# Second layer's scores: adding relations and summing heads for four steps at once

**Trace summary.** The page is one execution under the profiler, slowest core; times in us unless marked ns, Lnnn a source line. Parts: engine busy times, 40 slices in busy tenths (PEclk is TensorE's granted clock), DMA queues, the critical chain, the costliest instruction groups (busy, mean ns, idle before and its releaser), DMA issues. The chain is left out here.

```text
span 5259.0 us, 71021 instructions
## 1 busy us (share of the span) xinstructions
PE 4051.7 (77%) x18769; PEld 3020.6 (57%) x18769; DVE 2955.1 (56%) x7078; ACT 2117.2 (40%) x5005; POOL 2644.6 (50%) x2715
## 2 busy tenths in 40 slices
PE   1599996868976777749859668777599998888774
PEld 1357775756854544426648545555277765577663
DVE  5526546731037788867771366787522225688853
ACT  0356553543223433439733244443333334344221
POOL 1377775511204666749835367775200005777544
PEclk9799998988987867669969889888699999999877
DMA  5344446830125999948432344444100003333434
GB/s 171 117 154 153 156 153 201 253 125 17 37 66 152 322 313 305 306 139 257 142 110 72 100 122 127 128 128 94 50 1 0 0 2 113 102 102 101 106 107 127
DMA packets 449549, 687.84 MB, mean 131 GB/s; under 512 B 70658, under 2 KB 329992, under 8 KB 448801
## 3 DMA queue, kind: packets, MB, share of 16 engines
q0 software_dynamic: 115872, 335.54, 21.4%
q1 hardware_dynamic: 312355, 326.77, 20.1%
q10 hardware_dynamic: 20978, 21.42, 1.3%
HBM read 484.46 MB, written 199.87 MB: 130 GB/s over the span
## 5 line engine op out<-in xcount | busy, mean ns | idle before, releaser
L684 POOL DMA_INDIRECT m_rows<-support,edge x440 | 446.4, 1015 | 766.5 <-POOLq L129 632.6
L3978 POOL DMA_INDIRECT g_sp_rows<-h,src_at x440 | 444.2, 1010 | 143.5 <-issue 104.5
L2075 POOL DMA_INDIRECT messages<-m_rows,place_at x440 | 429.6, 976 | 157.9 <-issue 86.8
L3309 POOL DMA_INDIRECT g_sc_rows<-keyval,src_at x399 | 386.3, 968 | 170.3 <-issue 89.4
L3328 PE MATMUL g_sc_pair<-g1q_parts,g_sc_near 125*128 x1320 | 292.2, 344 | 121.7 <-DVE g_sc_rows L3367 95.2
L4027 PE MATMUL g_sp_bank<-g_sp_rows,g_sp_same 128*125 128x264 f32 x880 | 283.5, 435 | 107.7 <-DVE g_total L4176 104.8
L1102 ACT ACTIVATE f_hid<-f_h,f_shift,f_scale 128x375 f32<-128x375 f32 (+1 forms) x320 | 195.4, 611 | 291.5 <-PE f_h L1039 286.0
L1243 DVE SCALAR_TENSOR_TENSOR x<-f_y,f_comb,x 125x256 f32 x200 | 96.7, 483 | 381.3 <-PE f_y L1060 381.2
L705 PE MATMUL m_half<-m_rows,m_marks 128*125 128x256 f32 x880 | 231.9, 400 | 61.5 <-ACT m_marks L711 29.2
L743 DVE TENSOR_TENSOR g_total<-g_total,m_half 125x256 f32 x440 | 184.7, 420 | 123.0 <-PE m_half L705 99.6
L809 PE MATMUL g_sums_bank<-g_sums_rows,g_sums_marks 128*125 128x256 f32 x880 | 205.5, 390 | 60.3 <-ACT g_sums_marks L800 60.0
(11 more groups left out here) (771 smaller groups left out, 10619.6 us busy)
## 6 DMA issues: line engine op xcount, KB each, us to landing
g_sums_rows<-messages SPq DMA_DIRECT2D x110, 520.0 KB, 4.0
kept<-g_sc_rows SPq DMA_DIRECT2D x399, 128.0 KB
g_sp_rows<-kept SPq DMA_DIRECT2D x399, 128.0 KB
answer_rows<-zero ACTq DMA_DIRECT2D x1, 14592.0 KB, 64.6
m_local_in<-local_rows SPq DMA_DIRECT2D x55, 252.0 KB
near_rows<-m_near SPq DMA_DIRECT2D x55, 252.0 KB
g_sp_near<-near_rows SPq DMA_DIRECT2D x55, 252.0 KB
g_sc_near<-near_rows SPq DMA_DIRECT2D x55, 250.0 KB
```

What stands on the lines that cost most here:

```text
L684: nc.gpsimd.indirect_dma_start(self.rows[:, k, :], None, self.table, bass.IndirectOffsetOnAxis(ap=core.far_at[:, s:s + 1], axis=0)).then_i ...
L2075: nc.gpsimd.indirect_dma_start(core.messages, bass.IndirectOffsetOnAxis(ap=core.place_at[:, s:s + 1], axis=0), self.rows[:, k, :], None).t ...
L3309: nc.gpsimd.indirect_dma_start(rows[:, k, :], None, table, bass.IndirectOffsetOnAxis(ap=core.src_at[:, s:s + 1], axis=0)).then_inc(gathere ...
L3978: nc.gpsimd.indirect_dma_start(self.rows[:, k, :], None, self.table, bass.IndirectOffsetOnAxis(ap=core.src_at[:, s:s + 1], axis=0)).then_i ...
```

**Old kernel.**

| what | measured |
|---|---|
| median of the timed runs | 5260.08 us |
| span of the profiled execution | 5259.0 us |
| the stage of the change in it | about 1640 to 2260 us |
| in that stage: TensorE, VectorE, ScalarE, GpSimd busy | 458.85, 519.93, 226.60, 416.85 us of 620 |
| granted TensorE clock, seven stretches of the stage | 0.54 to 0.87 of full speed |
| busy share of the DMA engines, 1700 to 2260 us | 0.91 to 0.98 |
| GpSimd waiting for VectorE's sums (L3371) | 59.1 us before L3309, 15.2 us before L3307 |
| TensorE waiting for VectorE's products (L3367) | 95.2 us |

**Computes.**

```python
# query, keys: [nodes, 4, 64]; rel_w: [64, 64]; for every edge e and head h
#   score[e, h] = sum_d query[dst[e], h, d] * (key[src[e], h, d] + factor * rel_w[kind[e], d])
# then a softmax over the edges of each target node and a weighted sum of value rows.
```

**Modification.** The relation rows move out of the queries' banks into two banks of their own, each holding four steps; the queries of two steps now share one bank of 512 columns, and four of these replace three pairs of banks. VectorE's loop runs over fours of steps: one addition over 1024 columns, then the sum of the four before over 1024 columns, then two products over 512 columns, each followed by its turn of the second branch. Sixteen slots replace fourteen, and they are freed by fours. `alpha` is allocated after the scores instead of before, for room.

```diff
-    SLOTS, PAIR_BANKS, HELD = 14, 3, 3
-    PAIRS = STEPS // 2
+    SLOTS, PAIR_BANKS, HELD = 16, 4, 3
+    PAIRS, FOURS = STEPS // 2, STEPS // 4
...
-        banks = [ph.ps_pair(f"pair{k}") for k in range(PAIR_BANKS)]
+        banks, rel_banks = [ph.ps(f"pair{k}") for k in range(PAIR_BANKS)], [ph.ps(f"relation{k}") for k in range(2)]
...
-        def keys(pair):
-            k = 2 * pair % SLOTS
-            return rows[:, k:k + 2, 0:D]
+        def keys(first, steps):
+            k = first % SLOTS
+            return rows[:, k:k + steps, 0:D]
+
+        def asked(pair):
+            return banks[pair % PAIR_BANKS][:].rearrange("p (k d) -> p k d", k=2)
+
+        def relations(four):
+            return rel_banks[four % 2][:, 0:4 * dim].rearrange("p (k d) -> p k d", k=4)
...
-                    pool.wait_ge(scored, (s - SLOTS) // 2 + 1)
+                    pool.wait_ge(scored, (s - SLOTS) // 4 + 1)
...
                 if s % 2 == 0 and pair >= PAIR_BANKS:
                     pe.wait_ge(multiplied, pair - PAIR_BANKS + 1)
+                if s % 4 == 0 and s >= 8:
+                    pe.wait_ge(shifted, s // 4 - 1)
...
-                there = banks[pair % PAIR_BANKS][:, s % 2, D:D + dim]
+                there = relations(s // 4)[:, s % 4, :]
...
-            for turn in range(PAIRS + 2):
-                if turn < PAIRS:
-                    for k in (2 * turn, 2 * turn + 1):
-                        v.wait_ge(gathered[k % SLOTS], 16 * (k // SLOTS + 1))
-                    v.wait_ge(expanded, 2 * (turn + 1))
-                    nc.vector.tensor_tensor(heads_of(keys(turn)), heads_of(keys(turn)), over_heads(banks[turn % PAIR_BANKS][:, :, D:D + dim]), ALU.add).then_inc(shifted, 1)
-                if 1 <= turn < PAIRS + 1:
-                    pair = turn - 1
-                    v.wait_ge(shifted, pair + 1)
-                    nc.vector.tensor_tensor(keys(pair), keys(pair), banks[pair % PAIR_BANKS][:, :, 0:D], ALU.mult).then_inc(multiplied, 1)
-                if 2 <= turn:
-                    pair = turn - 2
-                    v.wait_ge(multiplied, pair + 1)
-                    nc.vector.tensor_reduce(scores[:, :, 2 * pair:2 * pair + 2].rearrange("p h k -> p k h"), heads_of(keys(pair)), AX.X, ALU.add).then_inc(scored, 1)
-                if turn < PAIRS:
-                    mix.dve_turn(v, turn)
-            v.wait_ge(scored, PAIRS)
+            def score(four):
+                v.wait_ge(multiplied, 2 * (four + 1))
+                there = scores[:, :, 4 * four:4 * four + 4].rearrange("p h k -> p k h")
+                nc.vector.tensor_reduce(there, heads_of(keys(4 * four, 4)), AX.X, ALU.add).then_inc(scored, 1)
+
+            for four in range(FOURS):
+                for s in range(4 * four, 4 * four + 4):
+                    v.wait_ge(gathered[s % SLOTS], 16 * (s // SLOTS + 1))
+                v.wait_ge(expanded, 4 * (four + 1))
+                there = heads_of(keys(4 * four, 4))
+                nc.vector.tensor_tensor(there, there, over_heads(relations(four)), ALU.add).then_inc(shifted, 1)
+                if four:
+                    score(four - 1)
+                for pair in (2 * four, 2 * four + 1):
+                    v.wait_ge(shifted, four + 1)
+                    nc.vector.tensor_tensor(keys(2 * pair, 2), keys(2 * pair, 2), asked(pair), ALU.mult).then_inc(multiplied, 1)
+                    mix.dve_turn(v, pair)
+            score(FOURS - 1)
+            v.wait_ge(scored, FOURS)
```

More of the change, by code:

```diff
@@ L3294, in over_heads @@
         def over_heads(ap):
-            return ap.unsqueeze(2).to_broadcast([W, 2, heads, dim])
+            return ap.unsqueeze(2).to_broadcast([W, 4, heads, dim])
         @block.gpsimd
@@ L3327, in _ @@
                 for i in range(PARTS):
-                    nc.tensor.matmul(banks[pair % PAIR_BANKS][:, s % 2, 0:D], near[:, g % HELD, k * W:(k + 1) * W],
+                    nc.tensor.matmul(asked(pair)[:, s % 2, :], near[:, g % HELD, k * W:(k + 1) * W],
                                      query[:, i, bass.ds(tile, 1), :].rearrange("p o d -> p (o d)"), start=i == 0, stop=i == PARTS - 1)
-                there = banks[pair % PAIR_BANKS][:, s % 2, D:D + dim]
+                there = relations(s // 4)[:, s % 4, :]
                 nc.tensor.matmul(there, which[:, g % HELD, k * W:(k + 1) * W], stacked[:], start=True, stop=False)
@@ L3917, in gnn1 @@
     with Phase(nc, "g1") as whole:
-        alpha, late = whole.sb("alpha", [W, STEPS, heads]), Late(whole)
+        late = Late(whole)
         scores, early_in = whole.sb("scores", [W, heads, STEPS]), whole.sem("early_in")
@@ L3923, in gnn1 @@
             edge_scores(core, "g1_sc", table, kept, parts, "L1_gnn_rel_w", 0.2, scores, heads, late)
-        space, total = whole.sb("own", [W, NT, D]), whole.sb("total", [P, NT, D + heads])
+        alpha, space, total = whole.sb("alpha", [W, STEPS, heads]), whole.sb("own", [W, NT, D]), whole.sb("total", [P, NT, D + heads])
         own = space[0:P]
```

**Effect.** Slower: a run takes 3.4% more time than it did.

| | kernel before | changed kernel |
|---|---|---|
| median | 5261.2 us (4 runs) | 5434.68 us (4 runs, 5418.35 to 5449.68) |
| profiled execution | 5259.0 us | 5429.8 us |
| first addition to last sum of the stage | 1642.6 to 2260.3 us | 1643.6 to 2428.7 us |
| VectorE busy in the stage | 519.93 us | 504.57 us |
| idle before VectorE's additions | 103.4 us | 265.9 us |

The ratio is 1.0335 with a 95% interval of 1.0312 to 1.0359: slower, by 173 us. The profiled spans differ by 170.8 us, and the stage alone grew by 167.4 us (785.1 less 617.7).

A forecast was written before the change was run, and what follows sets the result against it. The prediction took VectorE's chain, with TensorE's answers in it, to set most of the stage's pace. New waiting of 58 us less 13 us saved gave 45 us more: 5305 us, range 5250 to 5370.

The forecast's parts named there:

- What bounds the stage: In the stage of about 620 us, VectorE's chain, with TensorE's answers in it, sets most of the pace.
- The saving of the longer operations: On VectorE, two 1024-column operations replace four of 512 columns, saving about 0.1 us per four, 10 to 15 us over 110.
- The length of a round: VectorE idles some 2 us per affected four, near 3 us in CONTEXT turns; 54 fours give 115 us.
- two products of 380 ns: TensorE's turn of the second branch, counted within VectorE's some 2 us of idling per affected four.
- 0.6 us a step: TensorE's assumed pace for the two steps that follow its turn while VectorE stands idle.
- I count half: Of VectorE's 115 us of new waiting, 58 us counts; the rest replaces existing idle time or waiting for gathers.
- The way to the other side: Gathers set the pace, sixteen slots cover idle stretches, GpSimd waits less: about 5235 us; chance of faster 0.14.
- the circle: A four's addition needs TensorE's second pair, behind turn 2n, which mostly waits for VectorE's turn 2n - 1; 115 us before halving.

**Why the direction was right and the size was wrong.**

The forecast was 5305 us in a range up to 5370; the change took the kernel to 5434.68 us, 1.0335 times the time before (1.0312 to 1.0359). The main cause is the one that was forecast, but nearly four times as dear, 173 us and not 45: adding relations for four steps at once makes the addition wait for TensorE's second pair, which stands behind a turn of the second branch that itself waits for VectorE's turn just before the addition. VectorE's wait for TensorE ahead of its additions rose from 58.3 to 254.5 us. With TensorE's turns put two pairs later and nothing else touched, it fell to 51.5 us and the kernel took 5274.87 us; with the additions back to pairs, the kernel took 5254.89 us; with the second branch left out, the changed stage was no longer than the old one (568.1 against 583.2 us).

- **What bounds the stage** was read rightly: VectorE's chain with TensorE's answers in it. When that chain stretched, the gathers' wait for VectorE's sums rose from 59.1 to 241.0 us.
- **The saving of the longer operations, 10 to 15 us of VectorE's time,** was right: its busy time in the stage fell from 519.93 to 504.57 us, and a 1024-column operation lasts 1.22 us, as forecast from 685 ns at 512 and 1492 ns at 1280 columns. It bought no time.
- **The length of a round is the step that failed most.** The forecast put VectorE's new waiting at 115 us, before it took half: 24 us in the 25 LARGEST turns, 36 us in the 25 CONTEXT turns and 55 us in the READ periods (the three parts of the second branch). The waits for TensorE in VectorE's timeline of the changed kernel are 58.3 us in the LARGEST turns, 83.1 us in the CONTEXT turns, and 117.1 us from there to the end of the last READ period: 258.5 us. A round was sized as one TensorE turn and two steps, 2 us, or 3 us with ScalarE between. But TensorE's odd turn waits for VectorE's even one just as the even one waits for the odd one, so TensorE has none of the next four's first pair done in advance: two turns and four steps stand in the chain. In a LARGEST round (1730.95 to 1740.22 us) VectorE was idle 5.21 us of 9.27, in a CONTEXT round (1884.76 to 1895.59 us) 2.53 + 4.14 = 6.67 us of 10.83. In the READ part 44 additions waited, 2.7 us each, where 30 waits of 1.8 us were counted (at the 2 us stated they would have been 60 us, not 55).
- **TensorE's turn was read as two products of 380 ns.** The profile has 300 records of these products in 75 turns, so four in each, which overlap: the LARGEST turn of the kernel before takes 0.53 us from start to start, less than was counted. A CONTEXT turn has two more records behind its four and took 2.27 and 1.45 us in that CONTEXT round of the changed kernel.
- **TensorE's pace was taken from a fast stretch, 0.6 us a step, and this failed too.** Behind a wait of 3.89 us in the CONTEXT round two steps are 1.00 us apart, at a granted clock of 0.50 of full speed, the lower level of 1.2 GHz (1888.5 to 1892.7 us); at the end of the same round they are 0.59 us apart, at 0.90 (1892.8 to 1895.5 us). The granted clock over the LARGEST turns was 0.89 of full speed before (1680 to 1745 us) and 0.62 after (1680 to 1790 us); over the CONTEXT turns 0.98 before (1780 to 1852 us) and 0.72 after (1822 to 1956 us). The Trainium skill, "TensorE: Matmul & The Clock Gate", section "What's actually happening", says that the array runs at 1.2 GHz after being idle and at 2.4 GHz once it is busy; by that rule the steps after a wait should take longer, up to twice as long, and the trace agrees with 1.00 and 0.59 us. An estimate of the clock's share: TensorE's part of the LARGEST round, 6.01 us from its first turn to the next addition, would be 3.63 us with turns of 0.53, a pair of 1.18 and a last pair of 1.39 us, as the fast stretches have them. Those 2.4 us a round would be up to 29 of the 46.5 us that the LARGEST turns lost. No run here holds the clock up, so this share is not shown. The lower clock alone doesn't do it: without the second branch the changed kernel ran at a clock of 0.52 to 0.57 between 1700 and 2100 us, and its stage took 568.1 us.
- **"I count half" is the other step that failed.** The idea was that half of the new waiting would take the place of idle time that was there anyway. Some did: VectorE's waits before its additions for anything but TensorE fell from 45.1 to 11.4 us. But in those three parts VectorE had been idle for only 74.9 us, 10.1 of them in the LARGEST and 17.7 in the CONTEXT turns, so less than three tenths of 258.5 us could be replaced. Over the whole stage its idle time rose by 162.5 us before the additions and by 22.4 us before the CONTEXT operation, 185 us where 58 was forecast; less 15.4 us of saved work this is 170 us, and the profiled spans differ by 170.8.
- **The way to the other side** (gathers set the pace, 5235 us) didn't happen with the second branch in place. In the kernels without it the gathers did come closer to setting it: VectorE's additions waited 111.7 us for them in the changed one.

Some of the READ waits are of another kind. Before the addition at 2183.16 us, which waited 1.89 us, TensorE had waited 5.05 us for an operation over 640 columns of VectorE's turn (L3183), and did a pair behind it; before the next, which waited 1.48 us, TensorE worked on without such a wait and was still behind. How much of the 117.1 us each kind makes is not taken apart.

**What to carry to other kernels.**

When two engines work in step on several interleaved streams, note for each wait how many turns old the thing waited for is; merging two turns of one stream into one operation takes a turn of lead away from every other stream that shares its queue. Follow the circle through all turns that the merged operation now spans, not only the last, and discount the idle time that it makes by no more than the idle time that the waiting engine has now in those same turns (here 74.9 us against 258.5). Where the merged operation is wanted, the other stream's work can be moved behind it in the producing engine's order: here a move of two places gave back about 160 of 173 us.

**What the runs showed of the hardware.**

A low granted clock did not keep the stage long where TensorE was seldom waited for. The kernels without the second branch ran TensorE at 0.50 to 0.57 of full speed over most of the stage, which is close to its lower level of 1.2 GHz, lower than in any stretch of that length in the changed kernel, and had the shortest stages of all, since TensorE was then waited for only 40.9 us by VectorE's additions in the changed one. In the circle TensorE's steps are in series with VectorE's, and there the lower clock lengthens the round: in a round of the CONTEXT turns, TensorE's turn and pair at a granted clock of 0.50 (from 1888.51 us) took 2.27 + 1.97 us, and the next turn and pair at 0.90 (from 1892.75 us) 1.45 + 1.39 us. TensorE had waited 3.89 us before the slow ones and worked without a wait from there to the faster ones.
